# Entry of a gated graph cell: pre-spread bias, moved bias loads, early products on TensorE, reordered transposes

### What is the reference?

```python
# 2048 graphs of 50 nodes, hidden size 128, vocabulary 12501, all float32
hidden = emb[items]
input_in  = A[:, :, :n] @ (hidden @ w_in.T  + b_in)  + b_iah
input_out = A[:, :, n:] @ (hidden @ w_out.T + b_out) + b_oah
gi = concat([input_in, input_out], axis=2) @ w_ih.T + b_ih
gh = hidden @ w_hh.T + b_hh
resetgate = sigmoid(i_r + h_r)          # i_*, h_*: thirds of gi, gh
inputgate = sigmoid(i_i + h_i)
newgate   = tanh(i_n + resetgate * h_n)
return newgate + inputgate * (hidden - newgate)
```

### What does the change do?

Five edits at entry. The two biases are laid out in DRAM as a tile of 128 x 2 x 128 and loaded as `spread`, so that VectorE's multiplication with ones goes (1 KB of load becomes 128 KB). The loads of b_ih and b_tab move from GpSimd's queue to ScalarE's, behind the weights. ScalarE computes one sigmoid of a column of ones into a tile that nothing reads. TensorE makes eight 128 x 128 products of ones before its first transposes. The transposes of the second tile move from ahead of the first tile's products to between their two halves, and on VectorE the second split moves to between the first tile's two rows.

```diff
--- before
+++ after
@@ -37,6 +37,7 @@
 BANK = 512
 DIRECT, DIRECT_AT, DIRECT_STEP = 4, 13, 7
 ENTRIES = TABLE_TILES + DIRECT
+WARM = 8
 COLUMNS = 2 * (FULL_ROUNDS + 1) * BODY
 
 assert BODY % ROW_SLOTS == 0 and BODY % (X_SLOTS * AGG_BANKS) == 0 and BODY % (TRIO * ADJ_SLOTS) == 0
...
@@ -228,7 +228,7 @@
 
             load_emb(0)
             sp.dma_start(ident[:, :], identity).then_inc(ident_loaded, 16)
-            sp.dma_start(bias_agg[:, :], b_agg).then_inc(agg_bias_loaded, 16)
+            sp.dma_start(spread[:, :, :], b_agg).then_inc(spread_loaded, 16)
             for t in range(1, TABLE_TILES):
                 load_emb(t)
                 if t == ADJ_FROM:
...
@@ -257,8 +257,6 @@
 
         @block.gpsimd
         def _(pool):
-            pool.dma_start(bias_ih[:, :], b_ih.partition_broadcast(128)).then_inc(biases_loaded, 16)
-            pool.dma_start(bias_tab[:, :], b_tab.partition_broadcast(128)).then_inc(biases_loaded, 16)
             pool.iota(lane[:, :], [[0, 1]], base=0, channel_multiplier=1).then_inc(lane_ready, 1)
             pool.memset(adj[:, :, :, :, :], 0.0).then_inc(zeroed, 1)
             pool.memset(result[:, :, :, :], 0.0).then_inc(zeroed, 1)
...
@@ -308,7 +306,7 @@
 
             def sum_const():
                 pe.wait_ge(gate_weights_loaded, 16)
-                pe.wait_ge(spread_ready, 2)
+                pe.wait_ge(spread_loaded, 16)
                 for n in range(2):
                     last = nc.tensor.matmul(gate_ps[PAIRS - 1][:, 0:GATES * HIDDEN], spread[:, n, :], w_all[:, n, :],
                                             start=(n == 0), stop=(n == 1))
...
@@ -328,33 +326,40 @@
                     last = nc.tensor.transpose(agg_ps[:, at + n * 128:at + (n + 1) * 128], source, ident[:, :])
                 last.then_inc(emb_transposed, 1)
 
-            def linear(i):
+            def linear(i, n):
+                u = 2 * i + n
                 pe.wait_ge(emb_split, i + 1)
-                for n in range(2):
-                    u = 2 * i + n
-                    if u == PAIRS - 1:
-                        pe.wait_ge(bias_gate_ready, 1)
-                    if u >= PAIRS:
-                        pe.wait_ge(row_ready, u - PAIRS + 1)
-                    for b in range(2):
-                        for k, (x, w) in enumerate(((emb_high, w_tab_high), (emb_high, w_tab_low),
-                                                    (emb_low, w_tab_high))):
-                            last = nc.tensor.matmul(table_ps[u % PAIRS][:, b * BANK:b * BANK + PART],
-                                                    x[:, i % 2, n * 128:(n + 1) * 128],
-                                                    w[:, b * PART:(b + 1) * PART], start=(k == 0), stop=(k == 2))
-                    last.then_inc(linear_done, 1)
-
+                if u == PAIRS - 1:
+                    pe.wait_ge(bias_gate_ready, 1)
+                if u >= PAIRS:
+                    pe.wait_ge(row_ready, u - PAIRS + 1)
+                for b in range(2):
+                    for k, (x, w) in enumerate(((emb_high, w_tab_high), (emb_high, w_tab_low),
+                                                (emb_low, w_tab_high))):
+                        last = nc.tensor.matmul(table_ps[u % PAIRS][:, b * BANK:b * BANK + PART],
+                                                x[:, i % 2, n * 128:(n + 1) * 128],
+                                                w[:, b * PART:(b + 1) * PART], start=(k == 0), stop=(k == 2))
+                last.then_inc(linear_done, 1)
+
+            def warm_up():
+                pe.wait_ge(ones_ready, 1)
+                for _ in range(WARM):
+                    nc.tensor.matmul(gate_ps[0][:, 0:128], ones[:, :], ones[:, :], start=True, stop=True)
+
+            warm_up()
             pe.wait_ge(ident_loaded, 16)
             transpose_emb(0)
             sum_const()
-            transpose_emb(1)
             pe.wait_ge(w_tab_high_ready, 1)
             pe.wait_ge(w_tab_low_ready, 1)
-            linear(0)
+            linear(0, 0)
+            transpose_emb(1)
+            linear(0, 1)
             for i in range(1, ENTRIES):
                 if i + 1 < ENTRIES:
                     transpose_emb(i + 1)
-                linear(i)
+                for n in range(2):
+                    linear(i, n)
 
 
             def mark_banks():
...
@@ -423,6 +428,11 @@
         def _(act):
             act.dma_start(w_tab_sb[:, :], w_tab).then_inc(tab_weights_loaded, 16)
             act.dma_start(w_all[:, :, :], w_ih.rearrange("n k c -> k n c")).then_inc(gate_weights_loaded, 16)
+
+            act.dma_start(bias_ih[:, :], b_ih.partition_broadcast(128)).then_inc(biases_loaded, 16)
+            act.dma_start(bias_tab[:, :], b_tab.partition_broadcast(128)).then_inc(biases_loaded, 16)
+            act.wait_ge(ones_ready, 1)
+            nc.scalar.activation(rates[:, :], ones[:, 0:1], ACT.Sigmoid)
 
             act.wait_ge(tab_weights_loaded, 16)
             nc.scalar.activation(w_tab_high[:, :], w_tab_sb[:, :], ACT.Copy).then_inc(w_tab_high_ready, 1)
...
@@ -511,11 +521,6 @@
         @block.vector
         def _(dve):
             nc.vector.memset(ones[:, :], 1.0).then_inc(ones_ready, 1)
-            dve.wait_ge(ones_ready, 1)
-            dve.wait_ge(agg_bias_loaded, 16)
-            for n in range(2):
-                nc.vector.tensor_scalar(spread[:, n, :], ones[:, :], bias_agg[:, n:n + 1], None, ALU.mult)\
-                    .then_inc(spread_ready, 1)
             dve.wait_ge(w_tab_high_ready, 1)
             nc.vector.tensor_tensor(w_tab_low[:, :], w_tab_sb[:, :], w_tab_high[:, :].bitcast(f32),
                                     ALU.subtract).then_inc(w_tab_low_ready, 1)
...
@@ -535,19 +540,16 @@
             nc.vector.tensor_tensor(bias_tab[:, GH_RZ:GH_N], bias_tab[:, GH_RZ:GH_N],
                                     bias_gate[:, 0:2 * HIDDEN], ALU.add).then_inc(bias_tab_ready, 1)
             dve.wait_ge(bias_tab_ready, 1)
-            split_emb(1)
 
             bias_v = bias_tab[:, :].rearrange("p (b c) -> p b c", b=2)
 
-            def rows_of(i):
-                s = DIRECT + tile_at(i) % TABLE_SLOTS if direct_at(i) is None else direct_at(i)
-                for n in range(2):
-                    u = 2 * i + n
-                    dve.wait_ge(linear_done, u + 1)
-                    nc.vector.tensor_tensor(
-                        rows[:, s, n, 0:LINEAR].rearrange("p (b c) -> p b c", b=2),
-                        table_ps[u % PAIRS][:, :].rearrange("p (b c) -> p b c", b=2)[:, :, 0:PART],
-                        bias_v, ALU.add).then_inc(row_ready, 1)
+            def row_of(i, n):
+                s, u = DIRECT + tile_at(i) % TABLE_SLOTS if direct_at(i) is None else direct_at(i), 2 * i + n
+                dve.wait_ge(linear_done, u + 1)
+                nc.vector.tensor_tensor(
+                    rows[:, s, n, 0:LINEAR].rearrange("p (b c) -> p b c", b=2),
+                    table_ps[u % PAIRS][:, :].rearrange("p (b c) -> p b c", b=2)[:, :, 0:PART],
+                    bias_v, ALU.add).then_inc(row_ready, 1)
 
             def split_weights():
                 for n in range(2):
...
@@ -561,7 +563,10 @@
                     split_weights()
                 if direct_at(i) is None and t >= TABLE_SLOTS:
                     dve.wait_ge(row_stored[t % TABLE_SLOTS], 16 * (t // TABLE_SLOTS))
-                rows_of(i)
+                for n in range(2):
+                    row_of(i, n)
+                    if i == 0 and n == 0:
+                        split_emb(1)
                 if i + 2 < ENTRIES:
                     split_emb(i + 2)
                 if i == 3:
...
@@ -672,7 +677,8 @@
         "w_ih": np.asarray(L0_rec_w_ih).T.reshape(2, HIDDEN, GATES * HIDDEN),
         "b_tab": np.concatenate([np.asarray(L0_rec_b_in), np.asarray(L0_rec_b_out), np.asarray(L0_rec_b_hh)]),
         "b_ih": np.asarray(L0_rec_b_ih),
-        "b_agg": np.stack([np.asarray(L0_rec_b_iah), np.asarray(L0_rec_b_oah)], axis=1),
+        "b_agg": np.repeat(np.stack([np.asarray(L0_rec_b_iah), np.asarray(L0_rec_b_oah)], axis=1), 128, axis=1)
+        .reshape(HIDDEN, 2, 128),
     }
     arrays = {name: np.ascontiguousarray(a) for name, a in arrays.items()}
     nc = bacc.Bacc("TRN2", target_bir_lowering=False, num_devices=1)
```

More of the change, by code:

```diff
@@ L113, in build @@
         bias_gate = sbuf("bias_gate", [128, GATES * HIDDEN])
-        bias_agg = sbuf("bias_agg", [128, 2])
         ones = sbuf("ones", [128, 128])
+        rates = sbuf("rates", [128, 1])
         spread = sbuf("spread", [128, 2, 128])
@@ L148, in build @@
         gate_weights_loaded = sem("gate_weights_loaded")
-        agg_bias_loaded = sem("agg_bias_loaded")
+        spread_loaded = sem("spread_loaded")
         biases_loaded = sem("biases_loaded")
@@ L152, in build @@
         ones_ready = sem("ones_ready")
-        spread_ready = sem("spread_ready")
         const_summed = sem("const_summed")
```

### What does the profiler show before the change?

How to read it: one execution, slowest core, us unless ns; L and a number is a source line. 1 busy time by engine, 2 the same in 40 slices (tenths; PEclk the granted TensorE clock), 3 DMA queues, 4 the chain that set the end, 5 groups by cost and what they waited for, 6 DMA issues and landing times.

```text
span 1418.8 us, 29607 instructions
## 1 busy us (share of the span) xinstructions
PE 1395.6 (98%) x8952; PEld 1391.2 (98%) x8952; DVE 1123.2 (79%) x2016; ACT 1009.4 (71%) x2157; POOL 864.9 (61%) x865
## 2 busy tenths in 40 slices
PE   7998999999999999999999999999999999999998
PEld 6998999999999999999999999999999999999998
DVE  7986778778778778778777777877877877877877
ACT  2334777777777777777777777777777777777776
POOL 4002776676666666666666666666666666666660
PEclk9999999999999999999999999999999999999999
DMA  8998999999999999999999999999999999999993
GB/s 303 413 395 342 341 369 350 342 339 329 339 338 335 335 324 335 341 331 333 342 333 337 335 340 325 335 339 336 331 339 334 335 329 330 336 342 331 337 338 111
DMA packets 166806, 473.48 MB, mean 334 GB/s; under 512 B 31360, under 2 KB 81856, under 8 KB 166768
## 3 DMA queue, kind: packets, MB, share of 16 engines
q0 software_dynamic: 65440, 320.84, 66.0%
q1 hardware_dynamic: 93856, 112.91, 24.5%
q10 hardware_dynamic: 7472, 39.26, 6.8%
HBM read 380.60 MB, written 92.27 MB: 333 GB/s over the span
## 4 chain that ended last, share of the span: by engine, by line
PE 96%; DMA 2%; DVE 1%; issue 0%; ACT 0%; SPq 0%; POOL 0%; POOLq 0%; DVEq 0%
PE gate_ps L400 60%; PE agg_ps L383 29%; PE gate_ps L342 6%; DMA emb_rows<-emb 1%; PE agg_ps L328 1%; DMA table<-rows 0%; DMA bias_agg<-b_agg 0%; DMA rows<-table,near_index 0%; DVE rows L547 0%; PE gate_ps L313 0%; DVE diff L611 0%; DVE result L617 0%; DVE clamped L576 0%; DVE spread L517 0%; DVE new L592 0%
## 5 line engine op out<-in xcount | busy, mean ns | idle before, releaser
L299 POOL DMA_INDIRECT rows<-table,near_index x812 | 842.2, 1037 | 484.4 <-issue 216.0
L400 PE MATMUL gate_ps<-w_high,x_high 128*125 128x384 f32 x1640 | 594.8, 363 | 1.1 <-ACT gate_ps L470 1.1
L400 PE MATMUL gate_ps<-w_high,x_low 128*125 128x384 f32 x1640 | 556.0, 339 | 0.0
L400 PE MATMUL gate_ps<-w_low,x_high 128*125 128x384 f32 x1640 | 552.4, 337 | 0.0
L383 PE MATMUL agg_ps<-adj,rows 125*128 125x150 f32 x3280 | 486.1, 291 | 4.3 <-DMA rows<-table,near_index 4.3
L383 PEld LDWEIGHTS agg_ps<-adj,rows 125*128 125x128 f32 x3280 | 463.9, 189 | 4.6 <-DMA rows<-table,near_index 4.6
L462 ACT ACTIVATE x_high<-agg_ps 128x500 fp32r<-128x500 f32 x410 | 244.1, 595 | 168.6 <-PE agg_ps L383 166.0
L480 ACT ACTIVATE rz<-gate_ps 125x512 f32<-125x512 f32 x410 | 244.7, 597 | 147.5 <-PE gate_ps L400 146.3
L592 DVE TENSOR_TENSOR new<-rz,rows 125x256 f32<-125x256 f32 x410 | 174.7, 426 | 195.3 <-ACT rz L480 185.0
L584 DVE TENSOR_TENSOR x_low<-agg_ps,x_high 128x500 fp32r<-128x500 f32 x410 | 279.1, 681 | 50.2 <-ACT x_high L462 8.8
L400 PEld LDWEIGHTS gate_ps<-w_high,x_high 128*125 128x125 f32 x1640 | 306.1, 187 | 1.4 <-DVE x_low L584 1.4
(11 more groups left out here) (42 smaller groups left out, 444.2 us busy)
## 6 DMA issues: line engine op xcount, KB each, us to landing
out<-result SPq DMA_DIRECT2D x205, 256.0 KB
adj<-adjacency SPq DMA_DIRECT2D x548, 75.0 KB
table<-rows ACTq DMA_DIRECT2D x49, 768.0 KB, 6.7
rows<-table,near_index POOLq DMA_INDIRECT x812, 6.2
adj<-adjacency SPq DMA_DIRECT2D x274, 37.5 KB
emb_rows<-emb SPq DMA_DIRECT2D x49, 128.0 KB, 6.4
item<-items POOLq DMA_DIRECT2D x1, 432.0 KB, 4.2
w_all<-w_ih ACTq DMA_DIRECT2D x1, 384.0 KB, 4.4
```

The costliest lines, as they stand in the source:

```text
L299: pool.indirect_dma_start(out=rows[:, slot, q, :], out_offset=None, in_=table, in_offset=bass.IndirectOffsetOnAxis(ap=near_index[:, part, ...
L400: last = nc.tensor.matmul(pair[0:HALF, q * BANK:q * BANK + GATES * HIDDEN], x[:, x_slot, 2 * n + q, 0:HALF], w[:, n, :], start=False, stop ...
```

### How long did it take before?

| what | value |
|---|---|
| median of three runs | 1421.3 us (1421.1 to 1422.02) |
| profiled execution | 1420.6 us, its span 1418.8 us |
| granted TensorE clock, mean of the span | 0.996 |
| busy: TensorE / VectorE / ScalarE / GpSimd | 1395.6 / 1123.2 / 1009.4 / 864.9 us |
| chain that ended last | 96% TensorE, 2% DMA, 1% VectorE |
| moved by DMA | 473.48 MB, mean 334 GB/s |

### What was expected?

The prediction took TensorE's wait for the bias spread to bound the first 14 us, then VectorE and DMA the table phase. Earlier rows (near 9.5 against 13.07 us) plus a few tenths from transposes summed to 3.5 us: 1417.8 us, range 1415.0 to 1420.3.

### Did it help?

Run time stayed within half a per cent, down by 0.17%.

| | before | after |
|---|---|---|
| median, 19 runs each | 1421.1 us (1419.83 to 1423.09) | 1419.01 us (1417.8 to 1420.65) |
| ratio after to before | | 0.9983 (95% interval 0.9977 to 0.9989) |
| span of the profiled execution | 1418.8 us | 1416.0 us |

The ratio makes 0.0017 x 1421.1 = 2.4 us, by its interval 1.6 to 3.3 us: faster, and by just under 0.2%. The two medians themselves lie 2.09 us apart.

A forecast was written before the change was run, and what follows sets the result against it.

The forecast's parts named there:

- the loaded spread: At entry, loading the bias already spread removes 1.08 us on VectorE; w_tab_low and the first split no longer queue behind it.
- the faster constant: At entry, the constant's products take some 1.5 us instead of 2.90 if products of ones keep TensorE at its higher clock.
- no-change case: Whole kernel: 1.5 us or less of the gain is left, time about 1420.2 us; chance of the same 0.30.
- The loads: At entry, the spread and the gate weights were estimated to be in SBUF by 6 to 7 us.
- bias_gate could start near 8 us and the rows near 9.5: At entry, after the constant: bias_gate near 8 us against 11.49, first table rows near 9.5 against 13.07.
- The reordering: At entry, the second block's transposes leave the front of the first products, worth a few tenths of a us.
- Nearly all of the lead to the end: Table phase shifts as a whole, steady stage untouched: nearly all 3.5 us goes through to the end.
- The way to the other side: At entry, loads meet, TensorE idles and drops clock, or transfer backlog leads again; 1.5 us or less left; same, chance 0.30.

### Why was the prediction right in its path and too large in its sum?

The kernel became 2.4 us faster (ratio 0.9983, interval 0.9977 to 0.9989) because its table phase starts 2.2 us earlier, and that start goes through to the end. (This lead is read at the transposes of the tenth tile, where the tiles run at an even pace.) In the traces most of the earlier start comes with the move of the bias loads from GpSimd's to ScalarE's queue: done alone in the kernel before it gave a lead of 1.41 us, and undone alone in the changed kernel it took 1.41 us away (2.23 to 0.82). The forecast was 3.5 us. Its path from earlier first rows to an earlier end was right, and the time lies in its range; what it credited with the earlier start, the loaded spread and the faster constant, is worth 0.66 and 0.18 us in the traces, and an edit that it did not price gave the most. So the number came as near as it did partly by luck; 2.4 us lies about halfway between the forecast's 3.5 us and the 1.5 us of its no-change case.

- **The loads.** It was said that the spread and the gate weights would be in SBUF by 6 to 7 us. They were there at 6.1 and 5.8 us.
- **The constant.** It was said to fall from 2.90 to some 1.5 us if the products of ones keep TensorE at its higher clock. It took 1.53 us. But the gain was hidden: with the products of ones taken out, the constant took 2.90 us again, ended at 9.2 us, and the next step still waited for another load; in the trace the lead fell from 2.23 to 2.05 us only.
- **The step that failed: "bias_gate could start near 8 us and the rows near 9.5".** They started at 9.31 and 10.37 us. The sum had no term for the load of b_tab, which the change had put fourth on ScalarE's queue: it was issued at 2.21 us, landed at 9.21 us, and VectorE idled 2.84 us, until it had landed. With the spread and both biases set on chip instead, and the same bytes still loaded, bias_gate started at 7.25 us, the first rows at 8.30, the lead was 3.88 us and the time fell by 4.1 us. So a load that had not mattered before, when b_tab landed at 8.8 us and the constant held bias_gate until 11.49 us, became the bound as soon as the constant ahead of it was done by 7.77 us. By the trace it costs 9.31 - 7.77, some 1.5 us. No run removes this wait alone under otherwise equal conditions: where only the biases were set on chip, the spread's load landed at 7.6 us and hid the effect.
- **The reordering was counted as a gain of a few tenths.** No gain from it shows. The 0.41 us of the second tile's split went from ahead of the first row to behind it, and TensorE waited 1.57 us for that split: the first row is 2.70 us earlier, the second tile's products 2.3 us, and the even pace of the later tiles 2.2 us. The first row was the wrong mark to measure the lead by. The order was not tried by itself.
- **What made the gain.** In the traces its largest part is the edit that the sum left out. The move of the bias loads from GpSimd's to ScalarE's queue, done alone in the kernel before, gave a lead of 1.41 us and a ratio of 0.9988 (0.9979 to 0.9997). SyncE's third load, the 1 KB bias column, landed at 5.9 us instead of 7.2 there; from 5 to 6 us SyncE's queue had got 15.3% of the engines before the change while GpSimd's had 75.8%, and it got 35.7% beside ScalarE's queue in the changed kernel. The Trainium skill says in "DMA: Bandwidth & Descriptors", section "Queues, rings and completion order", that each DMA engine takes turns between the queues that have work, a whole packet at a time; these numbers fit it, since GpSimd's packets were the larger ones, 0.15 MB in 43 against 0.20 MB in 141 on ScalarE's queue. That the size of the packets is the cause is not shown: on ScalarE's queue the bias loads also stand behind 704 KB of weights, and no run tells the two apart. Two executions fit less well: in the kernels with the biases set on chip, whose bias loads are on ScalarE's queue too, the spread's load landed at 7.6 us and, with the spread set on chip as well, at 6.8 us. Whether the landing varies from run to run, or with these edits, is left open. With the spreading put back on VectorE, and all else as in the changed kernel, the lead fell from 2.23 to 1.57 us: the loaded spread's 0.66 us.
- **Nearly all of the lead to the end.** Right for the change: a lead of 2.2 us gave 2.4, and one of 3.88 gave 4.1. The way there is not even: behind the late embedding load near 73 us the traces run 1.4 us further ahead (the changed kernel) or lose their whole lead (the bias loads moved alone, 0.07 us behind at the last tile, after twelve products at the lower clock that took 3.20 us). The last table store, for which the steady stage waits, lands earlier by about the lead of the entry, 2.47 us in the changed kernel and 4.13 in the one without waits, but by 0.47 us only, of 1.41, with the bias loads moved alone. Behind that store the executions take the same 1288.0 to 1288.7 us, one with the spreading back on VectorE 1290.9 us, so its landing sets the end. From 30 to 60 us the DMA share is 1.03, before and after, and the last store took 7.74 us where it had taken 6.57: TensorE's own lead at its last tile, 3.6 us, overstated the gain. That the transfers, which began earlier, set the end of the phase fits these numbers; no run changed their bytes to show it.
- **The way to the other side was real, in some runs.** It was said that TensorE might idle between its transposes and the constant and fall back to the lower clock, and that 1.5 us or less would be left. With the bias loads back on GpSimd's queue the spread came at 7.7 us, TensorE idled 2.66 us, the granted clock then read 0.53 and the constant took 2.90 us, although the products of ones had run; the lead was 0.82 us. With the spreading put back on VectorE the constant took 2.90 us as well, behind 1.32 us of idle time; in the changed kernel it took 1.53 us behind 0.82 us.

How the 2.4 us divide between the parts is read from single traces, since the times of the variants (gains of 1.6 to 2.1 us) lie within each other's intervals.

### What carries over to other kernels?

Where an entry is a race of several loads into one step, list every load that this step waits for, with its landing time, before pricing a faster one: the gain ends at the next landing, here b_tab at 9.21 us. A small load on one queue can land earlier when other loads leave a second queue, as the 1 KB bias column did by 1.3 us when 512 KB went from GpSimd's queue to ScalarE's, behind the weights. In a phase whose DMA share is 1, as here, measure a lead by when the last transfer lands and not by how far the compute engines are ahead.

### What did the runs show of the hardware that was not expected?

A load of 1 KB issued at 1.66 us took 5.6 us to land beside 512 KB of bias loads on GpSimd's queue and 4.2 us beside the same loads on ScalarE's. A load of 128 KB in the same place took 4.4 us in the changed kernel, and 4.5 to 5.9 us in the three variants that load the spread and have the bias loads on ScalarE's queue. The two spreading operations on VectorE took 1.08 us in the kernel before, where a memset of 0.98 us on GpSimd began with them at 7.27 us, and 0.57 us with the spreading put back in the changed kernel, where that memset had begun at 5.47 us and had 0.42 us left; whether the memset slowed them was not tried. The profile's clock reads 1.00 at the entry of the kernel before, although its constant took 2.90 us against 1.53 after the change; at entry the pace of the products tells more than that reading.
